# The prologue of a token-embedding, attention and expert tower: magnitudes in pieces, sums before the query and key tables, values and router tables inside the first group

## The diff under test

The prologue is set up anew. In words:

- *Magnitudes in five pieces.* Sum, root and product are made for each chunk of frames; the floor is replaced by a tiny bias of the root; `mag` is stored frame by frame, and PE reads its weights with a stride of 17 floats. `onehot`, `sq`, `m2`, `root` and `mag` move from `reg_h` to `reg_a`, the ids to `w2s`, loaded and compared in two halves behind the magnitudes. GpSimd clears the slot rows.
- *Weight loads.* Stage 0 goes out behind the constants, stages 1 to 8 among and behind the other inputs, stage 9 behind the DFT; the mask and the row of ones behind the projection, stages 10 to 15 as before. The low halves of stages 0, 1 and 2 are made by VectorE, and ScalarE makes their high half in one pass.
- *Ten filler matmuls* of 512 columns on PE behind the projection, whose result nobody reads.
- *The moment table* is copied by VectorE.
- *Sums of groups 0 to 3 ahead of the query and key tables*, as four matmuls of 129 columns into one bank for each half; root and reciprocal work on 16 x 129. The first half's root comes on ScalarE behind six high halves, ahead of the copies of the query and key tables; the second half's sums stand behind the first product with the scores table.
- *Values, transposes of the value table and router tables in the first group*: values behind group 0's scores, transposes and router tables behind its probabilities' transposes, and the reciprocal of the second half behind the copies of the router tables.
- *SP:* the first two fills go out before the second half's store. The table of ScalarE for the Gelu is loaded behind the last residual.

The diff, cut to its core:

```diff
-        mag = carve(reg_h, 6600, P, [NFP, B * FR])
+        mag = carve(reg_a, 6790, P, [B * FR, NFP])
...
+            load_stage(sp, 0)
+            sp.dma_start(pw, proj_w).then_inc(ld_pw, 16)
...
-            load_stage(sp, 0)
-            load_stage(sp, 1)
-
+            for n in range(4, STAGES):
+                if n == STAGES - 1:
+                    sp.wait_ge(dft_done, len(chunks))
+                load_stage(sp, n)
             sp.wait_ge(enc_done, 1)
-            for n in range(2, STAGES):
-                load_stage(sp, n)
             sp.dma_start(mask, masks).then_inc(ld_mask, 16)
...
             send_inverse(0)
             spread_inverse(0)
             spread_inverse(1)
+            fill(0)
             send_inverse(1)
-            fill(0)
             spread_inverse(2)
...
+            nc.gpsimd.memset(x2w, 0.0).then_inc(fill_ready, 1)
...
+                if n in LOW_ON_DVE:
+                    nc.scalar.activation((w1s, w2s)[n % 2][:, 0, n // 2, :, :].rearrange("p k c -> p (k c)"), stage[n],
+                                         ACT.Copy, scale=W_SCALE).then_inc(pair_hi, 1)
+                    return
...
+            for c, (first, n) in enumerate(chunks):
+                act.wait_ge(m2_done, c + 1)
+                nc.scalar.activation(root[:, first:first + n, :], m2[:, first:first + n, :], ACT.Sqrt,
+                                     scale=1.0 / DFT_SCALE ** 2, bias=tiny[:, 0:1]).then_inc(root_done, 1)
+            for n in range(6):
+                pair_high(n)
...
+            deviations(0)
...
             copy_g(0)
-            pair_high(12)
+            deviations(1)
+            nc.scalar.activation(warm[:, 1:2], epsr[:, :], ACT.Exp)
...
-                    last = mm(bank[1][V:V + FR, b * DS:(b + 1) * DS], mag[0:kk, j, b * FR:(b + 1) * FR],
+                    last = mm(bank[1][V:V + FR, b * DS:(b + 1) * DS], mag[0:kk, b * FR:(b + 1) * FR, j],
                               pw[0:kk, j, :], start=(j == 0), stop=(j == NFP - 1))
             last.then_inc(enc_done, 1)
 
+            for i in range(10):
+                mm(bank[3][:, :], con[:, 0:P // 2].bitcast(F16), con[:, 0:256].bitcast(F16), start=True, stop=True)
...
             table_times_u(0)
+            sums(6)
+            sums(7)
             scores(0)
+            values()
             turn_u(0)
             turn_probs(0)
+            router_tables()
             table_times_u(1)
```

More of the change, by code:

```diff
@@ L70 @@
 EPS = 1e-5
+SEGS = 4
+SEG = WIN // SEGS
+SEG_ROWS = NG // 2 * SEGS
+LOW_ON_DVE = (0, 1, 2)
+TINY = 1e-30
 DFT_SCALE = 256.0
@@ L337, in load_stage, with pool_lows, wait_stage, wait_weights @@
                           ).then_inc(ld_stage[n % STAGES], 16)
+        def pool_lows(n):
+            return n - sum(m < n for m in LOW_ON_DVE)
+        def wait_stage(eng, n):
+            if n in LOW_ON_DVE:
+                eng.wait_ge(stage_free_v, LOW_ON_DVE.index(n) + 1)
+            else:
+                eng.wait_ge(stage_free, pool_lows(n) + 1)
+        def wait_weights(eng):
+            eng.wait_ge(stage_free, pool_lows(2 * E))
+            eng.wait_ge(stage_free_v, len(LOW_ON_DVE))
         block = ctx.enter_context(nc.Block())
@@ L1134, in _, with mz @@
             last.then_inc(m_done, 1)
+            def mz(g):
+                pe.wait_ge(z_ready, 2)
+                pe.wait_ge(ld_zc, 32)
+                pe.wait_ge(m_ready, 1)
+                if g >= 2:
+                    pe.wait_ge(zm_ready, 2 * (g - 1))
+                if g == 5:
+                    pe.wait_ge(qk_copied, 2)
+                bk = (0, 6)[g % 2]
+                for hf in range(2):
+                    last = mm(bank[bk + hf][0:KZ, 0:HW], mall[:, g // (NG // B), :],
+                              zall[:, g, hf * HW:(hf + 1) * HW], start=True, stop=True)
+                last.then_inc(mz_done, 1)
@@ new lines, in sums @@
+            def sums(g):
+                half, row = g // (NG // 2), g % (NG // 2) * SEGS
+                pe.wait_ge(zm_ready, 2 * (g + 1))
+                for n in range(SEGS):
+                    at_ = C_SUM + SEG_ROWS - 1 - row - n
+                    last = mm(bank[2 + half][0:SEG_ROWS, 0:SEG], con[0:KZ, at_:at_ + SEG_ROWS],
+                              (zm, zm_odd)[g % 2][:, n // 2, n % 2 * SEG:(n % 2 + 1) * SEG],
+                              start=(row + n == 0), stop=(row + n == SEG_ROWS - 1))
+                last.then_inc(zm_used, 1)
@@ new lines, in values @@
+            def values():
+                pe.wait_ge(sd_ready, 1)
+                for b in range(B):
+                    for kt in range(2):
+                        mm(bank[2][0:KZ, b * H:(b + 1) * H], tcT[:, kt, b, :], wv_s[:, kt, :],
+                           start=(kt == 0), stop=False)
+                    last = mm(bank[2][0:KZ, b * H:(b + 1) * H], con[0:1, C_ROW97:C_ROW97 + KZ], bv_s[0:1, :],
+                              start=False, stop=True)
+                last.then_inc(v_done, 1)
@@ new lines, in router_tables @@
+            def router_tables():
+                pe.wait_ge(tb_centred, 2)
+                pe.wait_ge(ut_ready, 2)
+                for kt in range(2):
+                    for b in range(B):
+                        at_ = (kt * B + b) * KZ
+                        last = nc.tensor.transpose(bank[5][:, at_:at_ + KZ], tb[:, b, kt * P:(kt + 1) * P],
+                                                   ident[0:KZ, 0:KZ])
+                last.then_inc(tvT_done, 1)
+                pe.wait_ge(tvT_ready, 1)
+                for n, src in enumerate((tcT, tvT)):
+                    for b in range(B):
+                        at_ = (n * B + b) * E
+                        for kt in range(2):
+                            last = mm(bank[6][0:KZ, at_:at_ + E], src[:, kt, b, :], wr_s[:, kt, :],
+                                      start=(kt == 0), stop=(kt == 1))
+                last.then_inc(lr_done, 1)
@@ L1135, in _ @@
+            mz(0)
+            mz(1)
+            sums(0)
+            mz(2)
+            sums(1)
+            mz(3)
+            sums(2)
+            sums(3)
             pe.wait_ge(ld_proj, 16 * 7)
@@ L1365, in constants @@
     con[:, C_TRI:C_TRI + P] = np.triu(np.ones((P, P)), 1)
-    for g in range(NG // 2):
-        con[:, C_SUM + g * (NG // 2) + g] = 1.0
+    con[:, C_SUM + SEG_ROWS - 1] = 1.0
     con[0, C_ROW97 + KZ - 1] = 1.0
```

240 lines of the change are left out of this document (103 added, 137 removed).

## What the kernel has to compute

```python
def tok(ids, emb, proj_w, proj_b, window):            # -> (2, 2048, 256)
    mag = stft_mag(one_hot(ids), window)               # n_fft 64, hop 64: 33 frames, 33 frequencies
    feat = linear_interp_last(mag, 2048)               # per vocab entry and frequency
    return concat([emb[ids], feat @ proj_w.T + proj_b])   # 179 + 77 columns

def attn(x, Wq, bq, Wk, bk, Wv, bv):                  # window of 2 tokens on both sides
    Q, K, V = x @ Wq + bq, x @ Wk + bk, x @ Wv + bv
    p = softmax(Q . K[s-2 .. s+2] / 16)
    return sum(p * V[s-2 .. s+2])

def ffn(x, router_w, router_b, w1, b1, w2, b2):       # 8 experts, top 2, capacity 1280, 256 -> 512 -> 256
    p, e = top_k(softmax(x @ router_w + router_b), 2)
    rows = scatter(x, slot(e, rank))
    return scatter_add(p / p.sum() * (gelu(rows @ w1 + b1) @ w2 + b2))

h = tok(x)
h = h + attn(layernorm(h))
h = h + ffn(layernorm(h))
```

## The kernel as it stood

| | |
|---|---|
| median of three runs | 424.61 us (421.54, 424.61, 425.0) |
| the profiled execution | 426.99 us |
| its span, from the first instruction to the last | 425.1 us |
| mean granted clock of TensorE | 0.894 of full speed |
| busy: PE, PEld, DVE | 339.5 us (80%), 260.0 (61%), 269.7 (63%) |
| busy: ACT, POOL | 217.0 us (51%), 229.5 (54%) |

### Its profile

The page is one execution under the profiler, slowest core; times in us unless marked ns, Lnnn a source line. Parts: engine busy times, 40 slices in busy tenths (PEclk is TensorE's granted clock), DMA queues, the critical chain, the costliest instruction groups (busy, mean ns, idle before and its releaser), DMA issues.

```text
span 425.1 us, 7014 instructions
## 1 busy us (share of the span) xinstructions
PE 339.5 (80%) x2469; PEld 260.0 (61%) x2469; DVE 269.7 (63%) x793; ACT 217.0 (51%) x464; POOL 229.5 (54%) x167
## 2 busy tenths in 40 slices
PE   4068975898697886401999999999999999999970
PEld 3067433676475654201788888888888888888860
DVE  5822668246768888861666666667666676766740
ACT  3135796677467874420545555455454455454530
POOL 1032872600067577677666664666657665476571
PEclk9998995699669895555899999999999999999996
DMA  7909923999044343467697775777887777654452
GB/s 164 273 3 353 381 81 152 404 419 362 33 147 164 127 148 113 141 208 206 156 174 116 114 113 75 96 121 106 95 92 102 115 116 113 101 65 52 51 60 26
DMA packets 83495, 63.11 MB, mean 148 GB/s; under 512 B 56208, under 2 KB 77073, under 8 KB 82082
## 3 DMA queue, kind: packets, MB, share of 16 engines
q1 hardware_dynamic: 68868, 43.25, 37.1%
q0 software_dynamic: 14592, 19.41, 27.0%
HBM read 16.09 MB, written 36.06 MB: 123 GB/s over the span
## 4 chain that ended last, share of the span: by engine, by line
PE 62%; DVE 18%; DMA 6%; ACT 4%; issue 3%; POOL 3%; SPq 2%; DVEq 0%; ACTq 0%
PE bank L1323 25%; PE bank L1335 24%; DMA reg_a<-inv_rows 2%; PE bank L1207 2%; DMA con<-consts 2%; DVE reg_z L1005 2%; PE bank L1118 2%; POOL out L494 2%; PE bank L1240 1%; POOL slot_rows L470 1%; DMA reg_z<-slot_rows 1%; PE bank L1260 1%; PE bank L1262 1%; PE bank L1216 1%; PE bank L1139 1%
## 5 line engine op out<-in xcount | busy, mean ns | idle before, releaser
L494 POOL DMA_INDIRECT out<-reg_h,meta x80 | 128.0, 1600 | 79.5 <-DVE reg_h L1089 55.4
L1323 PE MATMUL bank<-reg_z,w1s 128*128 128x320 f16 x768 | 119.6, 304 | 15.3 <-DMA reg_z<-slot_rows 15.3
L1335 PE MATMUL bank<-w2s,reg_h 128*128 128x256 f16 x960 | 117.6, 273 | 0.2 <-DVE reg_h L1082 0.2
L1335 PEld LDWEIGHTS bank<-w2s,reg_h 128*128 128x128 f16 x960 | 93.8, 98 | 15.7 <-DVE reg_h L1082 0.7
L1323 PEld LDWEIGHTS bank<-reg_z,w1s 128*128 128x128 f16 x768 | 76.2, 99 | 41.9 <-issue 15.3
L470 POOL DMA_INDIRECT slot_rows<-reg_z,slots x64 | 66.0, 1032 | 58.5 <-DVE slots L990 37.2
L671 ACT ACTIVATE reg_a<-bank,b1s 128x320 f32<-128x320 f32 x128 | 67.5, 528 | 40.0 <-PE bank L1323 39.9
L682 ACT ACTIVATE reg_h<-bank,meta 128x256 f32<-128x256 f32 x80 | 37.9, 474 | 64.4 <-PE bank L1335 64.4
L1080 DVE TENSOR_SCALAR reg_h<-reg_a 128x320 f16<-128x320 f32 x128 | 44.4, 347 | 39.8 <-ACT reg_a L671 39.7
L1082 DVE SCALAR_TENSOR_TENSOR reg_h<-reg_a,reg_h 128x320 f16<-128x320 f32 x128 | 63.1, 493 | 4.4
L1089 DVE SCALAR_TENSOR_TENSOR reg_h<-reg_p,meta,reg_h 128x256 f32<-128x256 f32 x80 | 38.8, 485 | 32.2 <-ACT reg_h L682 31.7
(11 more groups left out here) (166 smaller groups left out, 386.2 us busy)
## 6 DMA issues: line engine op xcount, KB each, us to landing
slot_rows<-reg_z SPq DMA_DIRECT2D x8, 1360.0 KB, 10.5
reg_h<-w SPq DMA_DIRECT2D x12, 512.0 KB, 8.9
out<-reg_p SPq DMA_DIRECT2D x8, 512.0 KB, 3.5
reg_w<-w SPq DMA_DIRECT2D x4, 512.0 KB, 10.6
reg_a<-inv_rows SPq DMA_DIRECT2D x8, 193.5 KB
out<-reg_z SPq DMA_DIRECT2D x1, 1280.0 KB, 17.0
out<-reg_h,meta POOLq DMA_INDIRECT x80, 3.8
reg_a<-masks SPq DMA_DIRECT2D x1, 1056.0 KB, 13.0
```

The lines of the kernel that those rows point to most:

```text
L494: nc.gpsimd.indirect_dma_start(out=out.rearrange("t p c -> (t p) c"), out_offset=bass.IndirectOffsetOnAxis(ap=meta[:, k, s, 0:1], axis=0), ...
L1323: last = mm(bank[n % 4][:, 0:CH], w1s[:, wp, e, kt, f * P:(f + 1) * P], xT[:, k % XB, 2 * xp + kt, c * CH:(c + 1) * CH], start=(kt == 0 an ...
L1335: last = mm(bank[4 + n % 4][:, 0:H], hT[:, k % 2, hp, f, s * P:(s + 1) * P], w2s[:, wp, e, f, :], start=(f == 0 and hp == 0 and wp == 0), ...
```

## Expected

Prologue chain, weight split and fills bound in turn ahead of 200 us; the fills set the gain: 75.0 - 69.3 = 5.7 us, so 426.99 becomes 421.3, less 2.4 to the median, 418.9 us; range 413.0 to 426.5.

## On the chip

The edit saved 1.0% of the run time.

| | before | after |
|---|---|---|
| median of 20 runs | 424.34 us | 423.77 us |
| lowest and highest | 421.54 and 426.56 | 417.10 and 428.27 |
| ratio after to before | | 0.9897, 95% interval 0.9868 to 0.9927 |
| profiled execution, span | 426.99, 425.1 us | 420.63, 418.8 us |
| mean granted clock in the profiled execution | 0.894 | 0.876 |

Every ratio with an interval is taken from the executions within 1.5% of a kernel's fastest, here all 20 of before and 9 of the 20 of after. By the ratio the gain is 4.4 us, in the two profiled executions 6.4 us, by the medians over all 20 executions only 0.57 us (0.9987): the gain is that of the changed kernel's faster half, and its times spread twice as far as before.

A forecast was written before the change was run, and what follows sets the result against it.

The forecast's parts named there:

- What bounds: Ahead of 200 us: prologue chain, weight split and fills bound in turn; fills set the gain, 75.0 us minus R'.
- R': Landing time of the second store of inverse rows in the changed kernel, forecast at 69.3 us against 68.81 before.
- Magnitudes, sums, first store: Prologue: projection from 14.5 to 21.6 us, sums end at 35.2, first store at 36.4, held in SP's queue, landing at 45.0.
- Strided weights: Rival at the projection: strided weight reads double its 7.1 us, ending 0.5 us slower at 425.1; chance 0.10.
- Filler matmuls: Ten matmuls behind the projection: 2.2 us, 4.4 at half clock, costing 0 to 1.9 us; taken as 0.
- half until about 55: First group: PE's clock is half after its pause from about 44 to 50.2 us, then full from about 55.
- the rival with the half clock: Half clock lasts through the whole first group: R' 76.5, slower by 1.5 us, 426.1; chance 0.15.
- scores start at 55.6: First group: table product 1.91 us from 50.2, then sums 2.1 and 1.4, so group 0's scores start at 55.6.
- The steps behind the transposes: First group, up to R': value table transposes and copy 1.0 us, router tables 1.7, copies and reciprocal 1.2, hand-overs 0.6.
- The rest until 200 us: Everything behind the landing of group 4's inverse row was taken as unchanged, with expert layers from near 194.5 us.
- The forecast's own range: Range of the main forecast alone, without rivals: 416.5 to 422 us, chance 0.45.
- the whole range: 413.0 to 426.5 us, from a full clock with a queue that holds nothing up to the half clock.

The follow-up runs named there:

- second run of the kernel: The changed kernel run again without any edit, on one chip beside the follow-up experiments: ratio 0.9927 to the kernel before.
- GpSimd was held: Changed kernel with values and router tables in PE's pauses, second reciprocal ahead of group 0's scores, GpSimd's stage 9 low half waiting until VectorE centred the value table: 0.9606.
- values in pauses: Changed kernel with the value products in PE's pause ahead of group 0 and router tables ahead of the probabilities' transposes: ratio 0.9799 to the kernel before.
- the reciprocal early as well: Changed kernel with values and router tables moved into PE's pauses and the second reciprocal ahead of group 0's scores: ratio 0.9731 to the kernel before.

## Looking back

### Why the prediction was right, step by step

**What bounds (right).** The time from the second store to group 4's row was forecast at 32.2 us and is 103.73 - 71.86 = 31.9. The fills are the gain: undone, it is gone. And that R' would hardly move (69.3 against 68.81), although the first store goes out some 22 us earlier, was its main statement.

**Magnitudes, sums, first store (right).** Projection from 14.80 (14.5 forecast) to 21.57 (21.6), sums to 34.57 (35.2), store at 35.98 (36.4), spread behind it from 43.46 (45.0).

**Strided weights (rival fell).** Stretches of line L1157 alone (columns as the earlier trace rows):

```profile
14.80:18.20 3.40, 3.40 (x27) 3.40 (x28) 1.00 1.08 282
18.20:21.57 3.37, 3.37 (x44) 2.96 (x41) 1.00 1.05 271
```

6.36 us of weight loads for 68 matmuls, 6.40 with contiguous columns before. The rule of "Advanced Engine Details and Errata" (Memory Cachelines) in the Trainium skill would have made this the place of a loss; in these rows a stride of 68 bytes costs PE's loads nothing. The page gives no size for the penalty; the doubling was the prediction's own.

**Filler matmuls (wrong).** I took 0 for their cost and named none for leaving them out. They are worth 0.0205 of the time by the ratios of two groups of runs, about 8.7 us (0.0159, 6.7 us, by the medians over all executions): they bridge VectorE's centring, and the clock stays at 1.00 until 45. That the forecast still held is because it assumed a full clock there.

**R' (wrong by 2.6 us).** The failing step is "half until about 55". In the profiled execution it was half until 83, so from the scores to the end of the probabilities' transposes it took 66.53 - 52.99 = 13.5 us where 9.2 were forecast; the rival with the half clock has 7.5 + 6.2 = 13.7 for it and was right about this stretch (11.3 in the second run of the kernel, where the clock was full from 58 to 61). Against it stands "scores start at 55.6": they started at 52.99, because in the profiled execution VectorE's first operation met no GpSimd subtraction (0.23 us, I had 1.62) and the store landed 1.5 us earlier. The steps behind the transposes took 5.3 us where 4.5 were forecast. The sum: 71.86 instead of 69.3, with errors on both sides. (Twelve passes at 1.03 / 4 us are 3.1 us, not 3.2, which changes nothing here.)

**The rest until 200 us (wrong by 2.5 us, the other way).** I took what follows the row as unchanged. The expert layers began at 194.06, 90.3 us behind the row's landing; before it was 200.05 - 107.2 = 92.8. Late row and shorter rest cancel, and 194.06 against a forecast of 194.5 is partly luck. None of these 2.5 us lies ahead of the first scatter (11.1 us behind the row in both); some 1.9 us lie in the scatters, where GpSimd waits less for VectorE's slots (the longest such wait is 1.36 us, 3.58 before), 0.7 in the transfers behind them. And VectorE's wait for the row, forecast at over 4 us, was 3.29.

**Chances.** The forecast's own range, 416.5 to 422, holds the ratio's time (0.9897 x 424.61 = 420.2) and not the median over all 20 executions, 423.77, which only the whole range (413.0 to 426.5) holds. The gain lies at the bound of what can be told from no change.

### What to carry to other kernels

A prologue that is shortened by 20 us is worth what reaches the next bound: follow the one event that sets that bound (here a store behind which all fills stand) through the new order, and count what was moved ahead of it. Work that is moved to "where it is hidden" must be priced at the clock of the place where it lands; in a pause that PE had anyway it cost nothing and, where VectorE came in time, also kept the clock (table product 1.10 us; 2.02 where normalising was late), in the middle of a dependent chain at half the clock it took 10 us. Before a large rearrangement, try the single line that the chain of waits names: here two lines of SP's queue gave all of the gain, and the large part paid only once values and the reciprocal stood in the right places and GpSimd was held (0.9606). Whether GpSimd held would win as much in the kernel before with its fills moved was not tried.

### What the runs showed of the hardware that was not expected

Half the clock outlasted dense work: in the profiled execution of after PE was busy 7.99 of 8.00 us from 54 to 62 and the granted clock stayed 0.50, with a pause of 3.2 us behind that; it rose at 83, with PE busy 16.25 of the 17.8 us ahead. In the second run of the same kernel it had risen at 58 already and fell again at 61.5, in the pause behind the values. Ten matmuls of 2.33 us together, in a place where PE otherwise paused for 2.25 us, kept 1.00 until 45 us; without them it was 0.50 from 25 on.

A VectorE operation on two operands in SBUF and a GpSimd subtraction exclude each other: one waits until the other ends. 98x16 took 0.16 to 2.11 us and 98x516 from 0.68 to 2.68 us; the other way round, GpSimd's subtraction at 46.53 in after took 2.67 instead of 2.12 us while VectorE's 98x516 ran. Where both started within 0.01 us it was now VectorE that waited (48.31, values in pauses), now GpSimd (46.53 in after). Multiplications with one operand in a PSUM bank (98x258) ran beside GpSimd at their usual pace: four in 1.41 us. "GPSIMD Engine Reference" (Specifications) in the Trainium skill says that GpSimd's access to SBUF is shared with VectorE and contends with its operations on two SBUF inputs; these rows agree. Two operations with one tensor operand were held as well, a TENSOR_SCALAR of 98x2 (2.13 us at 52.96 with values in pauses, 0.17 in after) and a COPY of 98x2 (1.44 us at 52.24 with the reciprocal early as well, 0.16 in after), while a RECIPROCAL of 16x129 was not (0.94 us at 53.60 there, beside a subtraction from 53.61 on). Less than a microsecond decides: with values in pauses GpSimd's subtraction began at 46.23 and normalising, from 46.42 on, took 4.57 us; with the reciprocal early as well one ended at 46.85, and normalising, from 46.56 on, took 0.93.
